# Filler matmuls in fourteen further waits of TensorE, in a four-block cross-attention kernel

**Profile.** The page is one execution under the profiler, slowest core; times in us unless marked ns, Lnnn a source line. Parts: engine busy times, 40 slices in busy tenths (PEclk is TensorE's granted clock), DMA queues, the critical chain, the costliest instruction groups (busy, mean ns, idle before and its releaser), DMA issues. The chain is left out here.

```text
span 277.8 us, 5140 instructions; the slowest of 8 cores (272.6 to 277.8 us)
## 1 busy us (share of the span) xinstructions
PE 235.9 (85%) x1773; PEld 151.6 (55%) x1773; DVE 160.9 (58%) x559; ACT 122.8 (44%) x262; POOL 49.0 (18%) x123
## 2 busy tenths in 40 slices
PE   5889979799887999677978786958988799899996
PEld 2456545455564875353544463525644354479995
DVE  6589346974427946789566574545924684343111
ACT  4556624366136373133751212233581347555552
POOL 7811011141330110401113320320101110010000
PEclk9999999999999999799999999965999979999999
DMA  6240496500001310041010000002400100000000
GB/s 141 58 126 6 143 280 227 167 6 21 11 0 37 109 68 0 17 111 55 4 30 2 0 0 0 1 10 50 151 4 0 28 2 1 2 0 4 0 2 19
DMA packets 10225, 13.15 MB, mean 47 GB/s; under 512 B 1120, under 2 KB 7384, under 8 KB 10072
## 3 DMA queue, kind: packets, MB, share of 16 engines
q1 hardware_dynamic: 10056, 12.79, 15.9%
q10 hardware_dynamic: 144, 0.04, 0.1%
HBM read 10.27 MB, written 0.13 MB: 37 GB/s over the span
## 5 line engine op out<-in xcount | busy, mean ns | idle before, releaser
L1494 ACT ACTIVATE P<-ST 128x512 f32<-128x512 f32 (+1 forms) x96 | 51.3, 587 | 22.8 <-PE ST L1147 14.8
L945 PE MATMUL SA<-max_pick,identb 128*128 128x512 bf16 x124 | 31.4, 383 | 0.0
L2021 DVE TENSOR_REDUCE NEG<-SA 128x2 f32<-128x512 f32 x48 | 29.9, 680 | 2.6 <-PE SA L1101 2.4
L1188 PE MATMUL W<-P,V 128*32 128x256 f32 (+1 forms) x384 | 24.1, 375 | 1.8 <-ACT P L1494 1.0
L1636 POOL TENSOR_TENSOR RS<-MV,minus_half 128x2 f32<-128x2 f32 x15 | 10.6, 707 | 79.2 <-DVE MV L1827 79.2
L2017 DVE CUSTOM_DVE_ANT_0 HB<-SA,mask_q 128x256 f32<-128x256 f32 x64 | 22.6, 421 | 1.1 <-PE SA L1101 1.1
L1101 PE MATMUL SA<-PK,PQ 128*128 128x256 bf16 (+1 forms) x96 | 17.0, 284 | 6.4 <-DVE PK L1999 2.1
L1671 POOL TENSOR_SCALAR HL<-NEG 128x8 bf16<-128x8 f32 x24 | 5.7, 236 | 85.9 <-DVE NEG L2021 45.1
L1564 ACT ACTIVATE HB<-ST,COL 128x256 f32<-128x256 f32 x32 | 15.1, 474 | 12.7 <-PE ST L1238 11.7
L1472 ACT ACTIVATE PQ<-W,ones_row 64x512 bf16<-64x512 f32 x20 | 13.6, 682 | 15.2 <-PE W L1045 15.0
L2027 DVE COPY OG<-W 128x256 f32<-128x256 f32 x12 | 5.1, 424 | 26.1 <-PE W L1188 26.1
(11 more groups left out here) (294 smaller groups left out, 438.1 us busy)
## 6 DMA issues: line engine op xcount, KB each, us to landing
EXPERT<-in_expert_mats SPq DMA_DIRECT2D x8, 512.0 KB, 5.1
ROW<-in_rows SPq DMA_DIRECT2D x1, 1796.0 KB
SQ<-Q SPq DMA_DIRECT2D x36, 32.0 KB
MAT<-in_mats SPq DMA_DIRECT2D x2, 512.0 KB, 12.0
MAT<-in_mats SPq DMA_DIRECT2D x1, 768.0 KB, 12.9
MAT<-in_mats SPq DMA_DIRECT2D x1, 704.0 KB, 5.6
SK<-K SPq DMA_DIRECT2D x18, 32.0 KB
MAT<-in_mats SPq DMA_DIRECT2D x1, 516.0 KB, 14.1
```

The source lines that it names most:

```text
L945: pe.matmul(SA[0][:, :], identb[:, :], max_pick[:, :, :].rearrange("p j c -> p (j c)"), start=True, stop=True)
L1188: last = pe.matmul(bank[32 * j:32 * j + 32, first:SEQ], v[:, kt, at:at + PV_ROWS], P[:, *probs(g, j, kt * SEQ, SEQ - first)], start=(kt == ...
L1494: act.activation(P[:, *probs(st.g, st.k, 0, used)], ST[n % EXP_BANKS][:, 0:used], ACT.Exp, scale=ATTN_SCALE).then_inc(sem["prob"], 1)
L2021: ins = dve.tensor_reduce(dst, tile, AX.X, ALU.max)
```

**Old kernel.**

- time, median of 3 runs: 276.47 us (275.98 to 279.54)
- profiled execution: 279.55 us; span of the slowest core 277.8 us
- spans of the 8 cores: 272.6 to 277.8 us
- PE busy: 235.9 us (85%), 1773 matmuls
- PEld / DVE / ACT / POOL busy: 151.6 / 160.9 / 122.8 / 49.0 us
- filler matmuls of `keep_warm` (L945): 124, 31.4 us
- DMA: 13.15 MB, mean 47 GB/s

**Reference program.**

```python
def block0(x, ctx):                      # softmax attention, 16 heads of 8, post-norm
    h = ln(x + mha(x, x, mask0)); h2 = ln(h + mha(h, ctx, mask1))
    return ln(h2 + relu(h2 @ ff1_w + b1) @ ff2_w + b2)
def block1(x, ctx):                      # the same, causal, key lengths counted from the scores
    x1 = ln(x + mha(x, x, causal)); x2 = ln(x1 + mha(x1, ctx))
    return ln(x2 + (relu(x2 @ fc1.T + b) @ fc2.T + b))
def block2(x, ctx):                      # linear attention, elu + 1 features, 8 heads of 16
    c = encoder_layer(ctx + ctx)
    x = x + ln(lin_attn(x, x) @ wm0); x = x + ln(lin_attn(x, c) @ wm1)
    return x + ln(relu(x @ w1) @ w2)
def block3(x, ctx):                      # pre-norm softmax attention, then 8 experts, top 2
    q = ln(x); x = x + mha(q, q); x = x + mha(ln(x), ln(ctx))
    return x + top2_experts(ln(x))
return block3(block2(block1(block0(x, ctx), ctx), ctx), ctx)
```

**Change tried.** A table `MORE_WARM` gives fourteen steps by name a number of filler matmuls, 48 together. A filler multiplies the constant `ones` (bf16, 128x128) with itself, broadcast to 512 columns, into the exponential bank whose turn is next, after a wait until all exponentials issued before it are read; nothing reads the result. For `x` they take the place of the four fillers in `SA[0]`; elsewhere they come directly ahead of the step, behind those of `keep_warm` where the step has some.

```diff
+MORE_WARM = {"x": 6, "a0q": 3, "a0qs0": 1, "a2l": 4, "y1": 5, "ls": 4, "lct": 2, "lc": 2, "q3": 8, "a4q": 2, "a4qs0": 3,
+             "a4m1/0": 4, "a5m0/3": 2, "a5m1/0": 2}
 KEEP_WARM = {"queries": 4, "turn": 8, "up": 2, "lin_kv": 2, "lin_out": 2, "out_turn": 2}
...
+                def more_warm(st):
+
+                    n = st.base.get("prob", 0)
+                    if n:
+                        pe.wait_ge(sem["prob"], n)
+                    for _ in range(MORE_WARM.get(st.name, 0)):
+                        pe.matmul(ST[n % EXP_BANKS][:, :], ones[:, :], ones[:, :].unsqueeze(1).to_broadcast([128, 4, 128]),
+                                  start=True, stop=True, skip_group_check=True)
+
                 def turn(st):
...
                         if s == 0:
                             pe.wait_ge(ones_made, 1)
-                            for _ in range(4):
-                                pe.matmul(SA[0][:, :], ones[:, :], ones[:, :].unsqueeze(1).to_broadcast([128, 4, 128]),
-                                          start=True, stop=True)
+                            more_warm(st)
                         pe.wait_ge(loaded[s], 16)
                         pe.wait_ge(identity_made, 1)
...
                         if st.s == 0 and st.kind in KEEP_WARM and st.kind != "queries":
                             keep_warm(st)
+                        if st.name in MORE_WARM and st.name != "x":
+                            more_warm(st)
                         kinds[st.kind](st)
```

**Predicted.** The prediction took the kernel as one long dependent chain, with TensorE on it mostly by its waits. It put 5 us of clock gain less 1 us of overruns, counted 3.2 us for the slowest core: 276.5 - 3.2 = 273.3 us, range 270.9 to 276.4.

**After the run.** Faster: a run takes 1.2% less time than it did.

| | before | after |
|---|---|---|
| time, median of 10 runs each | 279.19 us (275.98 to 279.66) | 275.00 us (273.84 to 276.71) |
| ratio | | 0.9883, 95% interval 0.9839 to 0.9928 |
| profiled execution, its slowest core's span | 279.55, 277.8 us | 274.58, 272.9 us |
| mean granted clock of the cores | 0.969 to 0.994 | 0.994 to 1.000 |

The kernel is 1.2% faster by the ratio, whose interval lies clear of 1. The runs of before gather near 276 and near 279.5 us: the median of the first three fell at the lower end (276.47 us), that of all ten at the upper one, and the two medians of the table alone would give 1.5%. The text goes by the ratio.

The account below looks back on a forecast made before the run.

Parts of the forecast that it names:

- a clock held up by fillers in idle waits: At TensorE's waits for layer-normed or split tiles: fillers that fit are free, and what can be won is the clock.
- Up to 4 us for the long fall behind the q3 norm: Fillers before the 2.04 us wait and the stacks behind it save most of that fall, up to 4 us on core 2.
- a price of 0.78 us for each microsecond of full clock lost: Whole span: core 2 lost 8.6 us of full clock, core 7 1.9 us, and core 2 was 5.2 us longer.
- About 1 us before the layer norm near 112 us: Fillers before the layer norm near 112 us save about 1 us of clock fall.
- 0.5 to 1 us of overruns at the small waits: At small waits, fillers longer than the idle time cost 0.5 to 1 us in all.
- the three fillers before the first query stack (0.7 us): Before the first query stack: 0.7 us of fillers overrun 0.33 us idle, though the idle would be longer at the high clock.
- Half of the fall near 222 us stays: The later fall near 222 us has only four fillers, so half of it was left in place.
- The time is that of the slowest of eight cores, and one of them needs only one fall left: Over all eight cores: one remaining fall sets the time, so 3.2 us was counted from 5 us less 1 us.
- The rival, fillers at half speed in front of ready work: Clock falls anyway, fillers take 0.48 us each; ten exposed give 281 us, barely short of 2% slower; no separate chance given.

**Why the prediction was right, and which of its steps were not.**

The main cause of the gain is TensorE's clock. With fillers of one column in place of 512 at the same steps (and the old four ahead of the first turn), the kernel took 0.9988 of the time before (0.9943 to 1.0034) and the clock fell as before; with 512 columns it took 0.9883 (0.9839 to 0.9928), and six of eight cores had a mean granted clock of 0.999 or 1.000 against 0.969 to 0.994. The Trainium skill, "TensorE: Matmul & The Clock Gate", in "Why this matters for your kernels", advises to leave no long idle gap between bursts of matmuls, so that the throughput does not drop in mid-kernel. The traces agree that the falls stand behind idle time, but here gaps shorter than those it warns of were enough: the longest single one of before was 2.04 us, and with eight fillers in it and nothing else changed, which left 0.31 us of it, two cores still fell behind it.

**Forecast: 273.3 us, 1.15% under before.** The measured ratio is 1.17% under it, and the median, 275.0 us, lies in the range of 270.9 to 276.4. The mechanism, a clock held up by fillers in idle waits, was right. That the two percentages agree so closely is partly luck: the sum came out by terms that missed on either side.

- **"Up to 4 us for the long fall behind the q3 norm" was too much.** The q3 norm is the layer norm whose turned tile feeds the fifth attention. The stage from its turn to the next one takes 30.1 us without a fall and 32.3 us with the longest one, so the fall cost 2.2 us. The term came from a price of 0.78 us for each microsecond of full clock lost, got from two cores whose spans differ by 5.2 us. That took the whole difference for clock that the profile counts as lost. Of it, 1.7 us arose ahead of 44 us, where both cores are granted 1.00 in every row; the next point tells what that was. Inside the stretch core 2 lost 5.1 us of full clock (0.64, 0.50 and 0.58 in three times 4 us; the first and the last of these rows stand below) and was 2.2 us later: 0.43 us for one lost. Nor is the price one number: core 0 lost 1.7 us in the same stretch (0.72 and 0.85) and was 0.3 us later, and after the change core 0 lost 1.7 us between 124 and 132 us (0.84 and 0.73) and was 1.1 us later. Half-speed matmuls cost less than they look, presumably because part of them ends while another engine is awaited anyway; that reason was only argued.

```profile
182.00:186.00 4.00, 2.63 (x8) 1.63 (x8) 1.46 (x4) 1.03 (x3) 1.02 (x2) 0.64 0.00 0
...
190.00:194.00 4.00, 3.81 (x20) 2.53 (x18) 2.44 (x5) 1.36 (x2) 0.00 (x0) 0.58 0.22 50
```

- **"About 1 us before the layer norm near 112 us" was twice too much.** The stage there takes 7.2 to 7.3 us on the five cores that fell before, and 6.75 us on every core after: 0.5 us.
- **The start was left out, and it is worth about 1.6 us on the median core.** The sum has no term for the ten fillers at the first loads. With all fillers but these ten the kernel took 0.9924 of before (0.9888 to 0.9960), and the median core reached the turn behind the first attention at 43.0 us; with them, at 41.4 us. The PEclk column shows 1.00 from the first microsecond. The lengths say otherwise: before, on core 7, six stack matmuls take 1.49 us at 10 us.

```profile
10.27 1.49 PE L1045 MATMUL W<-K,select_k 128*128 128x256 bf16 x6
12.00 1.14 PE L1045 MATMUL W<-K,select_k 128*128 128x256 bf16 x6 [0.25 <-issue]
12.98 0.38 PE L1101 MATMUL SA<-PK,PQ 128*128 128x256 bf16 x2
```

  On core 2 of before two maxima matmuls still take 0.63 us later than that:

```profile
13.24 0.63 PE L1101 MATMUL SA<-PK,PQ 128*128 128x256 bf16 x2
...
14.52 0.63 PE L1101 MATMUL SA<-PK,PQ 128*128 128x256 bf16 x2
```

  This is where the 1.7 us between these two cores go with the clock after all: cores 0, 4 and 7, at full speed from about 13 us, took 42.1 to 42.3 us to that turn, and cores 2, 5 and 6, still at half speed at 14.5 us, took 43.5 to 43.8. After, on core 3, the six stack matmuls take 0.82 us, and the three fillers behind the first turn take 0.91:

```profile
1.11 2.74 PE L956 MATMUL ST<-ones 128*128 128x512 bf16 x6 [1.11 <-DVE ones L1702]
...
4.42 0.91 PE L956 MATMUL ST<-ones 128*128 128x512 bf16 x3
...
9.37 0.82 PE L1054 MATMUL W<-K,select_k 128*128 128x256 bf16 x6
```

  Six cores are at the upper level from 4 to 6 us. Cores 1 and 7 are not: the two matmuls of a product (L1032) take 1.06 us there at 7.1 us, and 0.60 us on the other six. These two cores reach the turn behind the first attention at 42.4 and 42.1 us, the other six at 41.2 to 41.4. Core 1:

```profile
4.07 1.49 PE L956 MATMUL ST<-ones 128*128 128x512 bf16 x3
...
7.10 1.06 PE L1032 MATMUL W<-XT,MAT 128*128 128x256 f32 x2
```

  The Trainium skill, on the page named above in "What's actually happening", says that "the default state is throttled, and activity releases the throttle". By that rule, the lengths agree and the column does not: a granted 1.00 stands over matmuls at half speed.
- **"0.5 to 1 us of overruns at the small waits" did not come.** The stage with the eight fillers of the linear attentions (`ls`, `lct`, `lc`) takes 34.7 to 34.9 us against 34.7 to 34.8; the stage behind the layer norm near 112 us takes 6.75 us, which the three cores without a fall there took before too; the stage behind the q3 turn takes 30.1 us, which core 5, the one that never fell there, took before. The forecast compared the three fillers before the first query stack (0.7 us) with an idle time read on a core at half speed (0.33 us), and added that it would be longer at the high clock. It is: on core 5 of before, at full speed, the same wait is 0.75 us, and the three fillers went in without delaying the stage.
- **"Half of the fall near 222 us stays" was wrong, and so was its reason, that only four fillers stand there.** It went altogether: 28.0 us on all cores against 29.2 on two, so 1.1 us; the half that was to be saved has no figure of its own in the sum. With only the eight fillers before the q3 turn, and none near 222 us, it went too. In the three profiles without the added 512-column fillers in either stage, five of 24 cores took 32.3 us in the stage before, and exactly those five fell again in this one.
- **"The time is that of the slowest of eight cores, and one of them needs only one fall left" held.** Two cores now fall between 124 and 132 us, where none fell in the profile before, and pay 1.1 us. Nine more fillers there removed that fall on all cores of the profiled execution, but one fell at 38 to 46 us, and the kernel took 0.9896 of before. That fall and the first stage, up to the turn behind the first attention, which still takes 41.2 to 42.4 us by core, are what is left between the slowest core (272.9 us) and the fastest (271.5 us).
- **The rival, fillers at half speed in front of ready work,** did not occur behind the start. At the start the first six did run at half speed, 2.74 us, in a wait for a load that before let the first turn begin at 3.3 to 4.1 us; after, the first turn begins at 3.6 to 3.9 us.

What stays open: why the same waits let the clock fall on one core and not on its neighbour, with the same program (core 5 of before had the same 2.04 us wait before the q3 turn as core 2 and kept 1.00). That falls in one stage go with falls in a later one is shown (the five cores above); what decides it is not. The one-column kernel had the old four fillers ahead of the first turn, so that the gain of the start is the clock's rests on the lengths alone. It was also not tried which of the three steps of the start carries its share.

**What to carry to other kernels.**

Where a chain of small dependent matmuls leaves TensorE idle for one or two microseconds, look at the granted clock stage by stage and core by core, and price a fall by cutting all cores' timelines at the same instructions: stages without a fall are equal to 0.1 us, so the cost can be read off. Fillers sized to the wait (0.22 us from one filler of 512 columns to the next at full speed) cost nothing measurable there and hold the clock, but the time is that of the worst core: eight fillers at one step gained 0.4%, all those of eleven steps 0.8%, and the start 0.3 to 0.4%. At the start of a kernel trust the lengths of known matmuls, not the clock column.

**What the runs showed of the hardware.**

- Before, TensorE worked from 1.1 us on with gaps of 0.2 to 1.8 us and stayed at the lower level until 13 to 16 us by core (six 256-column matmuls in 1.49 us at 10 us on every core). With the ten fillers of the first 8 us in place of the old four it reached the upper level at 4 to 6 us on six cores, and on two at about 10. In both kernels the granted clock reads 1.00 there.
- With only the eight fillers before the q3 turn, two cores fell to 0.57 and 0.63 at 184 to 188 us with no idle time over 0.75 us since 172 us. A single long wait is not needed for a fall. Nor is it enough: before, core 5 kept 1.00 through one of 2.04 us.
- A fall of the same 1.7 us of lost full clock cost 0.3 us in one stage and 1.1 us in another.
- The Trainium skill, on the same page in "What's actually happening", says that the granted share of the clock is one of two levels and that the moment of change varies between runs of one kernel. By that, the rows agree: fillers of 512 columns came 0.43 or 0.22 us apart, so that a row's 0.57 or 0.79 is a mean of both levels, and eight cores with one program fell for different lengths (30.1 to 32.3 us for one stage).
